# A Mamba block with a gated FFN: one rounded product for the step size over 98 stacked rows, and whole units of state tiles moved from VectorE to ScalarE

## The diff under test

- z becomes one product in fp32r, a rounded format, over 98 rows. The left side stacks the rounded weights, the weights' remainders, the rounded weights again, and the bias's two parts; the right side stacks dt rounded, dt rounded, dt's remainder, and two rows of ones. The normed dt is therefore written three times before its transpose; a ScalarE copy rounds it, and a new VectorE instruction makes the remainder.
- The B rows no longer share the tile with dt: a second ScalarE copy puts them into rows of `xio`, and the x load waits for their store.
- All four tiles of units 0 and 16 go to ScalarE (unit 0 of the first sequence excepted), and in sequences 1 to 3 tile 2 of units 1 and 2 goes the way of their tile 0.
- The four logs of the softplus of slot 12 are divided over slots 12 and 13.
- The other half of z moves from slots 54, 55, 57, 58 to 55 to 58, with other banks, and some waits move with them.

```diff
-G = R + 1
-FN = F + 1
+G = 3 * R + 2
+FN = G + N
-Z0_AT, Z0_BANK = (54, 55, 57, 58), (3, 2, 3, 2)
+Z0_AT, Z0_BANK = (55, 56, 57, 58), (3, 2, 0, 3)
 def handed_over(u, first):
+    if u % N == 0 and not (first and u == 0):
+        return tuple(range(TC))
     if first:
         return () if u < FIRST_UNIT else (0, 2) if 11 <= u < 23 else (0,)
-    return () if 14 <= u < 16 else (0, 2) if 9 <= u < 13 or 16 <= u < 21 else (0,)
+    return () if 14 <= u < 16 else (0, 2) if u in (1, 2) or 9 <= u < 13 or 16 <= u < 21 else (0,)
...
-    after = {("row", 7): "b_half"}
+    after = {("row", 1): "b_half"}
...
-        wdt = sb("wdt", [G, D])
+        wdt = sb("wdt", [G, D], fp32r)
-        dtB = sb("dtB", [G + N, T])
+        dtB = sb("dtB", [G, T], fp32r)
+        b_rows = xio[3 * R:FN, 0, :]
+        wdt_raw = S[0:G, 0:D // T, :].rearrange("p a t -> p (a t)")
...
                     if after == "x":
+                        sp.wait_ge(b_out[1], (b + 1) * 16)
...
                 for t in range(TC):
-                    nc.scalar.activation(nrm[:, t, 0:R], ssm[:, t, 0:R], ACT.Copy, scale=ms[:, 2, t, 0:1])
-                    scaled = nc.scalar.activation(nrm[:, t, G:G + N], ssm[:, t, R:R + N], ACT.Copy, scale=ms[:, 2, t, 1:2])
+                    nc.scalar.activation(nrm[:, t, 0:3 * R].rearrange("p (q r) -> p q r", r=R),
+                                         ssm[:, t, 0:R].unsqueeze(1).to_broadcast([P, 3, R]), ACT.Copy, scale=ms[:, 2, t, 0:1])
+                    scaled = nc.scalar.activation(nrm[:, t, G:FN], ssm[:, t, R:R + N], ACT.Copy, scale=ms[:, 2, t, 1:2])
...
-                nc.scalar.copy(dtB[:, :], bank[0:G + N, :]).then_inc(dtT_done, 1)
+                nc.scalar.copy(dtB[:, :], bank[0:G, :]).then_inc(dtT_done, 1)
+                if not (isinstance(c, int) and c < 2):
+                    act.wait_ge(out_dma, (c - 1) * 16)
+                nc.scalar.copy(b_rows[:, :], bank[3 * R:FN, :]).then_inc(dtT_done, 1)
...
+            nc.scalar.copy(wdt[:, :], wdt_raw).then_inc(wh_done, 1)
             act.wait_ge(ssm_ps, 1)
...
+            act.wait_ge(wl_done, 2)
+            nc.scalar.copy(wdt[3 * R:3 * R + 1, :], wdt_raw[3 * R:3 * R + 1, :]).then_inc(wl_done, 1)
...
                     if s == S_Z1 + 7:
-                        for j in range(JH, KD):
+                        nc.scalar.preload_act_table_set("natural_log_exp_and_others")
+                    if s in (S_Z1 + 7, S_Z1 + 8):
+                        for j in (JH, JH + 1) if s == S_Z1 + 7 else (JH + 2, JH + 3):
                             softplus_log(b, j, v)
...
+            nc.gpsimd.tensor_tensor(wdt[second, :], wdt_raw[second, :], wdt[second, :].bitcast(fp32), ALU.subtract).then_inc(wl_done, 1)
...
+            def rest_dt(c, bank):
+                dve.wait_ge(dtT_done, 2 * c + 1)
+                low = slice(2 * R, 3 * R)
+                nc.vector.tensor_tensor(dtB[low, :], bank[low, :], dtB[low, :].bitcast(fp32), ALU.subtract).then_inc(dtl_done, 1)
...
+                    if s == S_DTT + 3:
+                        rest_dt(b + 1, pj[3])
...
             def to_delta(c, j, bank):
                 if j == 0:
-                    pe.wait_ge(dtT_done, c + 1)
+                    pe.wait_ge(dtT_done, 2 * c + 2)
+                    pe.wait_ge(dtl_done, c + 1)
+                    if isinstance(c, int) and c == 0:
+                        pe.wait_ge(wl_done, 3)
...
-                            pe.wait_ge(zd_done, (b - 1) * JH + 3)
+                            pe.wait_ge(zd_done, b * JH)
...
-                    elif q < 2:
-                        pe.wait_ge(g_done, (c - 1) * KH + 3 + q)
+                    elif q == 0:
+                        pe.wait_ge(zd_done, c * JH - 1)
+                    elif q == 1:
+                        pe.wait_ge(g_done, c * KH)
                     elif q == 2:
-                        pe.wait_ge(zd_done, c * JH)
+                        pe.wait_ge(zd_done, c * JH - 2)
```

More of the change, by code:

```diff
@@ L260, in build @@
         dtT_done = sem("dtT_done")
+        dtl_done = sem("dtl_done")
+        wh_done = sem("wh_done")
+        wl_done = sem("wl_done")
         cs_done = sem("cs_done")
@@ L302, in build @@
         last_ps = sem("last_ps")
-        consts = [(cw, conv_w), (cb, conv_b), (wx, w_x), (wdt, w_dt), (apar, a_par), (dpar, d_par)]
+        consts = [(cw, conv_w), (cb, conv_b), (wx, w_x), (wdt_raw, w_dt), (apar, a_par), (dpar, d_par)]
         N_INIT = 7
@@ L368, in write_b @@
             def write_b(q):
-                sp.dma_start(b_dram[q], dtB[G:G + N, :]).then_inc(b_out[q], 16)
+                sp.dma_start(b_dram[q], b_rows[G - 3 * R:, :]).then_inc(b_out[q], 16)
             def row(m):
@@ L384, in _ @@
                     for dst, src in consts:
-                        sp.dma_start(dst[:], src).then_inc(const_in, 16)
+                        sp.dma_start(dst if dst is wdt_raw else dst[:], src).then_inc(const_in, 16)
                     sp.dma_start(lnw[:, :], ln_w.partition_broadcast(P)).then_inc(const_in, 16)
@@ L388, in _ @@
                     keep(N_MADE + p - W_RING - 2, p % HI_RING)
-            sp.wait_ge(dtT_done, 1)
+            sp.wait_ge(dtT_done, 2)
             write_b(0)
@@ L447, in sequence @@
                     elif what == "b_rows":
-                        sp.wait_ge(dtT_done, b + 2)
+                        sp.wait_ge(dtT_done, 2 * (b + 2))
                         write_b(0)
@@ L548, in copy_squares @@
             def copy_squares(t, p_ssm):
-                nc.scalar.activation(nrm[:, t, 0:R], p_ssm[:, :, 0:R], ACT.Square)
-                nc.scalar.activation(nrm[:, t, G:FN], p_ssm[:, :, R:F], ACT.Square).then_inc(sq_done, 1)
+                nc.scalar.activation(nrm[:, t, 0:F], p_ssm[:, :, 0:F], ACT.Square).then_inc(sq_done, 1)
             def squares(c):
@@ L851, in _ @@
                     conv_silu(0, j)
+            second = slice(R, 2 * R)
+            pool.wait_ge(wh_done, 1)
+            pool.wait_ge(lo_done, len(FIRST))
+            nc.gpsimd.tensor_tensor(wdt[second, :], wdt_raw[second, :], wdt[second, :].bitcast(fp32), ALU.subtract).then_inc(wl_done, 1)
+            pool.wait_ge(wl_done, 2)
             pool.wait_ge(mse_done, 2)
@@ L937, in _ @@
             nc.vector.memset(shares[:, :, 1:3], 1.0 / N).then_inc(init_done, 1)
-            nc.vector.memset(nrm[:, :, R:G], 1.0).then_inc(init_done, 1)
+            nc.vector.memset(nrm[:, :, 3 * R:G], 1.0).then_inc(init_done, 1)
             xT_bank = [pj[2], pj[3], pj[2], pj[3]]
@@ L969, in rms_squares @@
                 nc.vector.tensor_reduce(ms[:, 0, :, 0:1], nrm[:, :, 0:R], AX.X, ALU.add).then_inc(ms_done, 1)
-                nc.vector.tensor_reduce(ms[:, 0, :, 1:3], nrm[:, :, G:FN].rearrange("p c (g n) -> p c g n", n=N),
+                nc.vector.tensor_reduce(ms[:, 0, :, 1:3], nrm[:, :, R:F].rearrange("p c (g n) -> p c g n", n=N),
                                         AX.X, ALU.add).then_inc(ms_done, 1)
+            def rest_dt(c, bank):
+                dve.wait_ge(dtT_done, 2 * c + 1)
+                low = slice(2 * R, 3 * R)
+                nc.vector.tensor_tensor(dtB[low, :], bank[low, :], dtB[low, :].bitcast(fp32), ALU.subtract).then_inc(dtl_done, 1)
             def hand_c(c):
@@ L1023, in _ @@
                                                op0=ALU.add, op1=ALU.mult).then_inc(u_done, 1)
+            dve.wait_ge(wh_done, 1)
+            ends = slice(3 * R, G)
+            nc.vector.tensor_tensor(wdt[ends, :], wdt_raw[ends, :], wdt[ends, :].bitcast(fp32), ALU.subtract).then_inc(wl_done, 1)
             rms_squares(0)
@@ L1030, in _ @@
             gate_silu(0, 0, pj[0])
+            rest_dt(0, dA[0])
             def first_pair(p):
@@ L1219, in transpose_dt @@
                 for t in range(TC):
-                    done = nc.tensor.matmul(bank[0:G + N, t * P:(t + 1) * P], nrm[:, t, 0:G + N], ident[:, :],
+                    done = nc.tensor.matmul(bank[0:FN, t * P:(t + 1) * P], nrm[:, t, :], ident[:, :],
                                             start=True, stop=True)
@@ L1355, in misc @@
                         j = Z0_AT.index(s)
-                        if j == 1:
+                        if j == 0:
+                            pe.wait_ge(dtl_done, b + 2)
+                        elif j == 1:
                             pe.wait_ge(sg_done, (b + 1) * KD + JH)
-                        elif j > 1:
-                            pe.wait_ge(zd_done, b * JH + j - 1)
+                        elif j == 2:
+                            pe.wait_ge(g_done, b * KH + 3)
+                        else:
+                            pe.wait_ge(zd_done, b * JH + 1)
                         to_delta(b + 1, j, pj[Z0_BANK[j]])
@@ L1587 @@
         "w_x": tiles(get("L0_attn_Wx").T),
-        "w_dt": np.concatenate([get("L0_attn_Wdt").T, get("L0_attn_dt_bias")[None]]),
+        "w_dt": np.concatenate(3 * [get("L0_attn_Wdt").T] + 2 * [get("L0_attn_dt_bias")[None]]),
         "conv_w": tiles(get("L0_attn_conv_w")),
```

## What the kernel has to compute

```python
# x: (4, 512, 512); D = 1024, N = 16, R = 32, INTER = 1376
xn = layernorm(x)
u, gate = split(xn @ W_in.T)
u = silu(causal_conv4(u) + conv_b)
dt, Bm, Cm = split(u @ Wx.T, [R, R + N])          # 32 + 16 + 16 columns, each RMS-normed
delta = softplus(dt @ Wdt.T + dt_bias)            # z = dt @ Wdt.T + dt_bias
state = exp(delta * A) * state + (delta * u) * Bm # for each of 512 steps, D x N states
y = (state @ Cm + u * D_param) * silu(gate)
s = y @ W_out.T
g = silu(((silu(xn @ w_gate.T) * (xn @ w_up.T)) @ w_down.T))
out = x + s * g
```

## The kernel as it stood

| | before |
|---|---|
| median of 3 runs | 1135.0 us |
| profiled execution | 1132.72 us |
| its span | 1130.9 us |
| TensorE (PE) busy | 1051.1 us, 93% |
| VectorE (DVE) busy | 1045.5 us, 92% |
| GpSimd (POOL) busy | 958.6 us, 85% |
| ScalarE (ACT) busy | 703.9 us, 62% |
| chain that ended last | PE 49%, DVE 26%, issue 9%, POOL 9%, ACT 6% |

### One profiled run, no edit

One profiled execution on the slowest core, in us unless ns is written; L12 is line 12 of the kernel. 1 busy time (PEld: TensorE's weight loads), 2 busy tenths in 40 slices (PEclk: granted clock), 3 DMA queues, 4 the chain that ended last, 5 costly groups with the idle time before them and its releaser, 6 DMA issues.

```text
span 1130.9 us, 14921 instructions
## 1 busy us (share of the span) xinstructions
PE 1051.1 (93%) x5072; PEld 751.4 (66%) x5072; DVE 1045.5 (92%) x1255; ACT 703.9 (62%) x1155; POOL 958.6 (85%) x524
## 2 busy tenths in 40 slices
PE   5989987989999999989999999998999999999767
PEld 4767765667567785666758786665858787555444
DVE  4599999999999999999999999999999999988895
ACT  5668657775665875576575877476665666355440
POOL 3578998999988899699978899789989899878871
PEclk9989998999999999999999999999999999999988
DMA  4647662633334454343325554243324442334410
GB/s 143 227 155 251 203 222 87 223 121 103 105 112 167 178 187 149 103 158 116 119 72 180 176 184 162 94 159 132 111 81 161 143 163 90 131 122 168 125 61 37
DMA packets 46550, 160.66 MB, mean 142 GB/s; under 512 B 5355, under 2 KB 5611, under 8 KB 37004
## 3 DMA queue, kind: packets, MB, share of 16 engines
q1 hardware_dynamic: 46332, 159.66, 41.1%
q10 hardware_dynamic: 144, 0.07, 0.0%
HBM read 135.33 MB, written 24.38 MB: 141 GB/s over the span
## 4 chain that ended last, share of the span: by engine, by line
PE 49%; DVE 26%; issue 9%; POOL 9%; ACT 6%; DMA 0%; DVEq 0%; SPq 0%; POOLq 0%
PE pj L1209 15%; DVE sb_h L1148 14%; PE hT L1501 10%; PE pj L1410 7%; DVE sb_yT L1066 6%; PE pj L1444 5%; POOL sb_dBu L882 4%; PE pj L1475 3%; PE pj L1227 2%; DVE sb_un L958 2%; PE pj L1519 2%; ACT dA L650 2%; POOL sb_yT L840 2%; PE pj L1214 1%; DVE sb_S L1092 1%
## 5 line engine op out<-in xcount | busy, mean ns | idle before, releaser
L882 POOL TENSOR_TENSOR sb_dBu<-sb_v,sb_bb 128x1024 f32<-128x1024 f32 x254 | 602.5, 2383 | 56.6 <-DVE sb_h L1148 41.9
L1148 DVE TENSOR_TENSOR_SCAN sb_h<-dA,sb_dBu 128x512 f32<-128x512 f32 x512 | 596.7, 1207 | 18.4 <-ACT dA L650 10.3
L650 ACT ACTIVATE dA<-sb_delta,sb_apar 128x512 f32<-128x512 f32 x510 | 346.9, 689 | 262.2 <-DVE sb_h L1148 259.6
L1209 PE MATMUL pj<-sb_x_hi,sb_w_sp 128*128 128x512 f32 x1208 | 341.2, 405 | 15.7 <-DVE sb_un L958 12.7
L1501 PE MATMUL hT<-sb_ident,sb_h 128*128 128x128 f32 x2048 | 284.9, 281 | 46.9 <-DVE sb_yT L1066 36.1
L1501 PEld LDWEIGHTS hT<-sb_ident,sb_h 128*128 128x128 f32 x2048 | 241.6, 144 | 129.6 <-issue 48.1
L1209 PEld LDWEIGHTS pj<-sb_x_hi,sb_w_sp 128*128 128x128 f32 x1208 | 218.0, 190 | 77.2 <-issue 23.5
L1066 DVE SCALAR_TENSOR_TENSOR sb_yT<-hT,sb_cs,sb_yT 128x512 f32<-128x512 f32 x342 | 242.5, 735 | 24.1 <-PE hT L1501 23.0
L840 POOL TENSOR_TENSOR sb_yT<-sb_yT,sb_part 128x512 f32<-128x512 f32 x134 | 172.0, 1283 | 46.0 <-ACT sb_part L753 46.0
L1209 PE MATMUL pj<-sb_x_lo,sb_w_sp 128*128 128x512 f32 x604 | 164.2, 394 | 0.0
L753 ACT ACTIVATE sb_part<-hT,sb_cs_act 128x512 f32<-128x512 f32 x134 | 91.5, 683 | 91.0 <-PE hT L1501 85.2
(11 more groups left out here) (143 smaller groups left out, 783.9 us busy)
## 6 DMA issues: line engine op xcount, KB each, us to landing
sb_w_sp<-w_cache SPq DMA_DIRECT2D x55, 1024.0 KB, 4.8
sb_ring<-w_ring SPq DMA_DIRECT2D x67, 512.0 KB, 3.7
sb_bb<-b_rows SPq DMA_DIRECT2D x128, 256.0 KB, 3.7
w_cache<-sb_w_sp SPq DMA_DIRECT2D x19, 1024.0 KB, 4.9
sb_xio<-x SPq DMA_DIRECT2D x7, 1024.0 KB, 7.1
out<-sb_xio SPq DMA_DIRECT2D x3, 1024.0 KB, 5.7
sb_xio<-x SPq DMA_DIRECT2D x4, 256.0 KB, 3.5
out<-sb_xio SPq DMA_DIRECT2D x4, 256.0 KB, 2.0
```

What stands on the lines that cost most here:

```text
L650: nc.scalar.activation(dA[g % 2][:, :], delta[:, j, :], ACT.Exp, scale=apar[:, j, n:n + 1]).then_inc(dA_done, 1)
L882: nc.gpsimd.tensor_tensor(dBu[:, dbu_buffer(s), :, :], v[:, j:j + 2, :], bb[:, i % B_RING, :].unsqueeze(1).to_broadcast([P, 2, T]), ALU.mu ...
L1148: nc.vector.tensor_tensor_scan(h[:, i % 2, 2 * part + e, :], dA[g % 2][:, :], dBu[:, dbu_buffer(s), e, :], 0.0, ALU.mult, ALU.add).then_in ...
L1209: done = nc.tensor.matmul(bank[:, :], w[:, kk * P:(kk + 1) * P], xs[:, kk, :], start=(p == 0), stop=(p == len(products) - 1))
```

## On the chip

New time over old: 0.9843, so faster.

The kernel takes 1117.26 us (median of 4, 1115.61 to 1119.92) against 1135.49 us before on the same chip (1133.61 to 1137.75): ratio 0.9843, 95% interval 0.9825 to 0.9861, 18.2 us less. Forecast were 1114 us and a range of 1104 to 1125 us.

A forecast was written before the change was run, and what follows sets the result against it. VectorE and TensorE were taken to alternate as the limit. Terms of 3 x 3.2 + 2 + 3 x 1.8 + 4 x 0.9 + 3 x 1.2 gave 24 us, 21 kept: 1114 us, range 1104 to 1125.

The forecast's parts named there:

- the picture of two limits falling together: Slots 1 to 8 of later sequences: TensorE's and VectorE's limits fall together, 3.2 us each; 2 us in sequence 0.
- these slots and the logs: Slots 1 to 8 of sequences 1 to 3 at 3.2 us each, plus 0.9 us each for splitting the logs.
- the other half of z: Slots of the other z half: VectorE idles 2.1 us in 17; 2.6 us less 0.8, so 1.8 us, three times.
- unit 16: Two tiles of unit 16 taken off VectorE: 1.2 us in each of three sequences.
- z and the logs in sequence 0: Sequence 0: 2 us for its first slots, held up more by GpSimd, and 0.9 us for the split logs.
- The start: Start of the kernel: gains about a microsecond on z and loses it on the remainders.
- z as something that pays by itself: TensorE's 4.88 us slots: single z pass takes about 0.8 us from each of 28, some 22 us if nothing steps in.
- The logs: Splitting the logs returns part of the 1.9 us VectorE idles there: 0.9 us, four times.
- The loss at the boundary: Next feed-forward product's new wait on the third z's last reader: takes back perhaps 0.8 us of 2.6.
- GpSimd as the reason for keeping 21 of 24 us: GpSimd is full right after the shortened slots, so 21 us of the summed 24 us were kept.
- The strongest way to the slower side: Longer hand-over and GpSimd's six additions, ahead of full stretches, stall scans in every sequence: 1140 us; slower given 0.04.

## Looking back

### Why the prediction was right, and which of its steps were not

The outcome: 1117.26 us after 1135.49 us, 18.2 us faster, where 1114 us (1104 to 1125) had been forecast. Its main cause is that the z product and the tiles were changed together. In slots 2 to 13 of each later sequence VectorE, TensorE and ScalarE were nearly equally late, so that a gain on one was lost to the next. With the tiles alone a sequence of 263.7 us became 1.06 us shorter, with the z product alone 1.19 us, with both 4.64 us, and with the divided logs too 5.32 us. The mechanism is VectorE's wait for TensorE's transposes in slots 8 to 13: 1.5 us before, 3.7 us with the tiles alone, none as soon as z is one pass. TensorE's slots there were 4.88 us apart as long as z was an fp32 product, whatever else was changed, and mostly 3.85 us with the rounded one.

- **What held: the picture of two limits falling together; the size in part by luck.** The forecast put 3.2 us on slots 1 to 8 of each later sequence and 24 us on all, and kept 21. Measured were 3.3 us in slots 2 to 7, 2.8 us in slots 8 to 13, and 17.4 us from the first scan on. But terms too small and too large made up for each other. For these slots and the logs, 4.1 us a sequence were counted in sequences 1 to 3, and 6.1 came, of which slots 20 to 23 lost 3.6 in all. For the other half of z 5.4 us were counted in all and 0.3 came, for unit 16 3.6 and 0.8, for z and the logs in sequence 0 2.9 and 1.6. The start was put at nothing, and the first scan came 0.3 us later.

- **z as something that pays by itself: a step that failed.** The prediction read slots of 4.88 us on the chain, all TensorE, took 0.8 us off each of 28, and put that at 22 us if nothing else stepped in, of which VectorE would keep part. The size of the step was right: 1.0 us off each of TensorE's slots. But the z product alone, with its new slots, left the kernel at 1136.17 us (ratio 1.0007). In sequence 0, where no tile was given away before unit 16, 2 us had been counted for it; in the full change slots 2 to 9 there kept their length to 0.02 us, and 1.6 us came only in slots 10 to 19, from z and the logs together. The chain names the one engine that came last, and doesn't say how close the second was. In slots 2 to 7 VectorE was busy in 24.26 of 24.26 us in sequence 0 and in 25.28 of 25.28 us in sequence 2, and that row would have said so. The prediction had no such row; the one from which it took GpSimd's idle time there is of slots 11 to 14.

- **The tiles pay in full where VectorE is full, and little elsewhere.** Five tiles took 3.3 us from slots 2 to 7, 0.66 us each, in every run that had them. For the two of unit 16 the forecast counted 1.2 us, three times; slots 34 to 37 gave 0.2 us in sequences 1 and 2, and 0.7 us in the last. In sequence 2 VectorE came to wait 1.0 us there for the transposes of the output that TensorE had yet to make. In sequence 0 they gave 0.7 us, and slots 48 and 49 took 1.0 us back.

- **The logs were mis-sized, in a way that depends on the rest.** Forecast were 0.9 us a sequence. Alone they gave 1.2 us in slots 10 to 13, and half of it was lost again in slots 20 to 23, behind GpSimd. With z and tiles already changed, dividing them took 2.15 us off slots 8 to 13, from 25.14 to 22.99 us: the only wait of VectorE that was left there was 2.1 us for ScalarE. Of that 1.55 us were lost again in slots 20 to 23 of sequences 1 and 2.

- **The loss at the boundary had the wrong term and size.** For the other half of z, in slots 54 to 58, the forecast counted 2.6 us won in each of three sequences, less 0.8 us for the next feed-forward product's new wait on the third z. TensorE's only wait of slots 58 to 65 that the trace shows is another, 2.9 us for VectorE's `yT`. What cost was a wait of GpSimd's, which makes the first inputs of the next sequence from the second z, a product that moved from slot 55 to 56. GpSimd's wait there went from 2.9 to 4.9 us, and slots 60 to 1 became 1.6 us longer, three times. With z's slots and waits moved and nothing else the kernel took 1139.29 us against 1135.09. So of the 2.1 us that slots 56 to 59 won in sequences 1 and 2, only 0.5 stayed; in sequence 0 they won 1.2 us, less than was lost.

- **GpSimd as the reason for keeping 21 of 24 us was right.** It is full from slot 8 to slot 19 of the later sequences, and slots 20 to 23 take 15.48 us instead of 13.94 in sequences 1 and 2 and 0.5 us more in the last, 3.6 us in all. Its two extra additions a sequence show nothing by themselves: with the tiles and the short z but the old logs nothing was lost there, with the logs alone, without any extra addition, 0.66 us, with tiles and logs 0.57. It is the earlier scans that meet it, and the more the others gain, the more of it shows; how much of the 1.54 us of the full change the additions add wasn't measured.

The strongest way to the slower side was that the longer hand-over of dt (a second ScalarE copy, a VectorE remainder) and GpSimd's additions stall every sequence, up to 1140 us. There were losses of 1.6 and up to 1.5 us a sequence, but not from these: the first came, larger still at 2.6 us, with the old hand-over and z's slots moved, and the second showed, as 0.66 us, with the logs alone. Both were outweighed.

### What to carry to other kernels

When two engines are both nearly full in a stretch, a gain on one alone is given back within a few slots: take VectorE's idle time and its waits in the stretch behind, as well as the chain, before putting a price on either half. Price parts that meet in one stretch together, and once the stretch is clear, look for what the next engine in line holds there. And when a product is moved by a slot, ask each of its readers how long it will wait, and not only the next user of its bank: here it was an engine three slots ahead.

### What the runs showed of the hardware

**Two engines that block each other.** At the start, the two kernels with the short z but the logs undivided were late, though their code up to the first scan is that of the kernel after. With the short z and the tiles VectorE's two gated products of the convolution took 4.64 us together, beside GpSimd's remainders; in the kernel after they took 2.44 us, and the next VectorE instruction took 3.28 us where the same one takes 1.22 us in the other run. VectorE's and GpSimd's timelines with the short z and the tiles:

```profile
41.41 4.64 DVE L1055 SCALAR_TENSOR_TENSOR sb_un<-sb_v,sb_un 128x512 f32<-128x512 f32 x2
43.17 2.33 POOL L877 TENSOR_TENSOR sb_wdt<-sb_S,sb_wdt 32x1024 fp32r<-32x1024 f32 x1 [0.61 <-ACT sb_wdt L640]
46.09 1.22 DVE L1059 TENSOR_TENSOR sb_wdt<-sb_S,sb_wdt 2x1024 fp32r<-2x1024 f32 x1
```

and of the kernel after:

```profile
40.41 2.44 DVE L1058 SCALAR_TENSOR_TENSOR sb_un<-sb_v,sb_un 128x512 f32<-128x512 f32 x2
42.17 2.91 POOL L880 TENSOR_TENSOR sb_wdt<-sb_S,sb_wdt 32x1024 fp32r<-32x1024 f32 x1 [0.66 <-ACT sb_wdt L640]
42.89 3.28 DVE L1062 TENSOR_TENSOR sb_wdt<-sb_S,sb_wdt 2x1024 fp32r<-2x1024 f32 x1
```

In the first, GpSimd's remainder ends at 45.50 us and VectorE's product 0.55 us later; in the second, GpSimd ends at 45.08 us and VectorE 1.09 us later. The last gated product takes 0.69 us and VectorE's remainder 1.22 us where nothing is in the way, so both seem to have begun only when GpSimd had ended: it looks like taking turns, with whole instructions. Whether the new weight remainders at the start stand in the way of the last convolution product depends on which of two instructions comes first. The Trainium skill, "SBUF — State Buffer", section "Who interferes with whom", says that a VectorE instruction with two SBUF inputs and a GpSimd instruction that reads SBUF exclude each other for a whole instruction, and that the order of issue decides who is held; these rows agree. In the late case TensorE waited 1.59 us for the held product, the products with `Wx` (dt, B and C) came 3 us later, and its granted clock fell. The stretch from 45 to 50 us with the short z and the tiles:

```profile
45.00:50.00 5.00, 3.89 (x13) 3.50 (x14) 3.52 (x10) 1.62 (x5) 0.88 (x2) 0.54 0.65 256
```

and of the kernel after:

```profile
45.00:50.00 5.00, 4.96 (x22) 3.76 (x20) 3.09 (x10) 2.90 (x9) 2.70 (x3) 1.00 0.48 202
```

Four split-weight products in that stretch took 2.05 us where the kernel after needs 1.18. How often each order comes up in the timed runs is open: only one execution of each kernel was profiled. It is a likely reason why z alone, 2.9 us shorter from first to last scan, was not faster by the clock of the whole kernel, but it isn't shown to be: the first scan started at 65.7 us there, and at 63.2 us in the kernel with the divided logs alone, which has none of the new work at the start, against 59.2 us before.

**A table load has no drain around it here.** It takes 1.28 us, and the next log starts 0.01 us after its end (642.25 + 1.28, then 643.54). The Trainium skill, "ScalarE: Activation LUTs", section "What ACT_TABLE_LOAD costs", gives about 1283 ns for the load, which this trace shows too, and a drain of about 1380 ns more for a switch of sets, which these rows don't show; the measurement decides for this kernel.

**One fp32r product over 98 rows in place of an fp32 product over 33.** On the chain the fp32 product took 1.05 us of a slot; with the fp32r product TensorE's slot was 1.03 us shorter (3.85 after 4.88), of which 0.74 us are the product's: the next group of products starts 0.31 us behind it. The number of partitions cost nothing that could be seen in ScalarE's work: the second ScalarE copy took 0.58 us for 18 rows as the first did for 98 (0.59 us), and the three copies of dt in one activation took 0.36 us where one copy took 0.31.
